# One masking instruction a quad in a two-layer graph network kernel

**Trace summary.** The page is one execution under the profiler, slowest core; times in us unless marked ns, Lnnn a source line. Parts: engine busy times, 40 slices in busy tenths (PEclk is TensorE's granted clock), DMA queues, the critical chain, the costliest instruction groups (busy, mean ns, idle before and its releaser), DMA issues. The chain is left out here.

```text
span 2144.6 us, 23756 instructions
## 1 busy us (share of the span) xinstructions
PE 1843.2 (86%) x8438; PEld 903.8 (42%) x8461; DVE 1703.3 (79%) x2417; ACT 1407.5 (66%) x2069; POOL 447.7 (21%) x262
## 2 busy tenths in 40 slices
PE   4778989899898989989798998989899897989785
PEld 1423355335443345433553344433454335543332
DVE  2787888797887988789887878889887897879713
ACT  1795668675786758766686657867488575867411
POOL 1001130231303221131302313032311313021212
PEclk9658979999899989999899998999899997999998
DMA  6321323123121232113331231212321123300000
GB/s 177 86 98 61 82 86 108 70 66 73 64 83 70 69 79 100 53 65 77 91 108 70 51 87 50 99 70 69 79 99 50 70 62 105 109 31 11 1 20 20
DMA packets 56489, 156.65 MB, mean 73 GB/s; under 512 B 9376, under 2 KB 21536, under 8 KB 56352
## 3 DMA queue, kind: packets, MB, share of 16 engines
q1 hardware_dynamic: 51888, 138.33, 21.9%
q0 software_dynamic: 4480, 16.78, 2.1%
HBM read 87.70 MB, written 17.04 MB: 49 GB/s over the span
## 5 line engine op out<-in xcount | busy, mean ns | idle before, releaser
L737 ACT ACTIVATE scores<-scores,negmax 128x1024 f32<-128x1024 f32 x512 | 586.3, 1146 | 302.4 <-DVE negmax L926 301.8
L926 DVE CUSTOM_DVE_ANT_0 scores<-SP,bias 128x1024 f32<-128x1024 f32 x512 | 613.4, 1221 | 120.8 <-PE SP L489 79.7
L895 DVE TENSOR_TENSOR ground<-ground,edge 128x1024 f32<-128x1024 f32 x512 | 654.9, 1338 | 59.9 <-ACT ground L712 59.5
L712 ACT ACTIVATE ground<-SP 128x1024 f32<-128x1024 f32 x512 | 496.8, 1028 | 218.0 <-PE SP L415 212.9
L489 PE MATMUL SP<-kst,qst 96*128 96x512 f32 x1024 | 481.7, 566 | 93.3 <-DVE negmax L926 87.7
L415 PE MATMUL SP<-qst,kst 97*128 97x512 f32 x1024 | 365.2, 465 | 19.4 <-ACT ground L712 14.0
L435 PE MATMUL GB<-ground,vals 128*32 128x512 f32 x2048 | 286.6, 633 | 52.0 <-DVE ground L895 51.5
L489 PEld LDWEIGHTS SP<-kst,qst 96*128 96x128 f32 x1024 | 209.8, 222 | 276.1 <-DVE negmax L926 183.6
L415 PEld LDWEIGHTS SP<-qst,kst 97*128 97x128 f32 x1024 | 173.6, 195 | 254.8 <-ACT ground L712 193.9
L553 PE MATMUL GB<-edge,turned 128*128 128x512 bf16 x489 | 151.3, 388 | 17.4 <-POOL x1c L1163 9.5
L1114 POOL TENSOR_SCALAR small<-mv 128x4 f32<-128x4 f32 x16 | 12.2, 764 | 715.4 <-DVE mv L866 715.4
(11 more groups left out here) (117 smaller groups left out, 2144.1 us busy)
## 6 DMA issues: line engine op xcount, KB each, us to landing
adj_n<-in_adj SPq DMA_DIRECT2D x64, 512.0 KB, 3.4
qst<-scores SPq DMA_DIRECT2D x192, 128.0 KB, 2.3
kst<-adj_t SPq DMA_DIRECT2D x128, 128.0 KB, 2.4
turned<-in_adjT SPq DMA_DIRECT2D x32, 512.0 KB, 4.8
xT<-in_xT SPq DMA_DIRECT2D x8, 1024.0 KB, 7.6
kst<-x1c SPq DMA_DIRECT2D x64, 128.0 KB, 2.4
adj_t<-in_adjT SPq DMA_DIRECT2D x16, 512.0 KB, 4.2
x1c<-in_adjT SPq DMA_DIRECT2D x16, 512.0 KB, 4.3
```

Source lines behind the costliest of these rows:

```text
L712: act.activation(probs[q % PSLOTS][:, 2 * hp:2 * hp + 2, :], SP[p % 2][:, :].rearrange("p (h n) -> p h n", h=2), ACT.Exp).then_inc(s["prob ...
L737: act.activation(scores[u % SLOTS][:, :], scores[u % SLOTS][:, :], ACT.Exp, scale=-1.0, bias=negmax[:, h, t:t + 1], accum_out=rowsum[:, h, ...
L895: dve.tensor_tensor(tile, tile, bc(edge[:, t, j % NH * HALF:(j % NH + 1) * HALF], [P, 2, HALF]), ALU.min).then_inc(s["prob_masked"], 1)
L926: dve.tensor_tensor_reduce(out=scores[u % SLOTS][:, :], in0=SP[u % 2][:, :], in1=bias[t % 2][:, :], scale=-1.0, scalar=-NEG_INF, op0=ALU.a ...
```

**Starting point.**

| | before |
|---|---|
| median of 3 runs | 2145.35 us (2138.22 to 2146.44) |
| the profiled execution | 2146.65 us |
| its span | 2144.6 us, mean granted TensorE clock 0.906 |
| TensorE (PE) busy | 1843.2 us, 86% |
| VectorE (DVE) busy | 1703.3 us, 79%, 2417 instructions |
| ScalarE (ACT) busy | 1407.5 us, 66% |
| masks, line 895 | 512, 654.9 us |

**Reference program.**

```python
q = (x @ Wq + bq).reshape(b, n, H, HD)      # b = 8, n = 1024, H = 8 heads, HD = 32
k = (x @ Wk + bk).reshape(b, n, H, HD)
v = (x @ Wv + bv).reshape(b, n, H, HD)
scores = jnp.einsum('bnhd,bmhd->bhnm', q, k) * scale
mask = (adj == 0)[:, None, :, :]
scores = jnp.where(mask, jnp.float32(-jnp.inf), scores)
attn = jax.nn.softmax(scores, axis=-1)
h = jnp.einsum('bhnm,bmhd->bnhd', attn, v).reshape(b, n, d)
h = h @ Wo + bo
# then x + h, a layer norm, and a second layer: means over the neighbours of a label,
# a gated recurrent update (sigmoid, sigmoid, tanh) and a layer norm
```

**Modification.** One `tensor_tensor` over the four heads of a quad (128x2048) stands where two over two heads each (128x1024) stood. It waits for both exponentials of the quad and raises `prob_masked` by 2.

```diff
@@ -887,13 +887,11 @@
                     dve.wait_ge(s["edge_made"], up("edge_made", 0))
                     for j in range(QUARTERS):
                         for t in range(NT):
-                            for hp in range(2):
-                                p = (j * NT + t) * 2 + hp
-                                dve.wait_ge(s["prob_made"], up("prob_made", p + 1))
-                                tile = probs[(j * NT + t) % PSLOTS][:, 2 * hp:2 * hp + 2, :]
-
-                                dve.tensor_tensor(tile, tile, bc(edge[:, t, j % NH * HALF:(j % NH + 1) * HALF], [P, 2, HALF]),
-                                                  ALU.min).then_inc(s["prob_masked"], 1)
+                            q = j * NT + t
+                            dve.wait_ge(s["prob_made"], up("prob_made", 2 * (q + 1)))
+                            tile = probs[q % PSLOTS][:, :, :]
+                            dve.tensor_tensor(tile, tile, bc(edge[:, t, j % NH * HALF:(j % NH + 1) * HALF], [P, GH, HALF]),
+                                              ALU.min).then_inc(s["prob_masked"], 2)
                             if j > 0 and t == 3:
                                 normalise(j - 1)
                             if before and j == 0 and t == 4:
```

**After the run.** The edit cost 2.2% of the run time.

| | before | after |
|---|---|---|
| median | 2141.78 us (4 runs) | 2187.33 us (4 runs) |
| ratio | | 1.0216, interval 1.0175 to 1.0258 |
| span of the profiled execution | 2144.6 us | 2181.0 us |
| mean granted TensorE clock | 0.906 | 0.897 |

What follows compares the result with a forecast made beforehand. The prediction took VectorE and TensorE as nearly balanced in the attention stages. 8 us gained from cheaper masks less 5 us lost at the stage ends made 3 us gained: 2142.5 us, between 2131 and 2153.

Steps and rivals of the forecast that it cites:

- within 0.5%: Whole kernel: the time stays within 0.5% of the kernel before, chance 0.62.
- A fused mask takes 2.24 us: VectorE masks: one instruction per quad saves 0.054 us of fixed cost, 14 us of VectorE time over 256 quads.
- A little over half of that counts, 8 us gained: Attention stages: of 14 us saved on VectorE 8 count, as TensorE has its own work in quads with projections.
- The later start costs nothing while VectorE is behind: Masks waiting for the second exponential: free within a stage, 0.65 us later at its end, 5 us lost over eight stages.
- The loop over three buffers closes in 6.2 of 6.9 us: Values product, scores to exponentials, two exponentials and mask: together 6.2 us, fitting in the 6.9 us of three quads.
- The strongest way to a slower kernel: VectorE caught up: the 0.98 us wait reaches TensorE two or three times more per stage, 20 us lost, 2157 us; slower 0.16.

**Why the kernel is slower and the prediction missed it.**

The prediction was 2142.5 us, within 2131 to 2153, "within 0.5%" likeliest. The kernel took 2187.33 us, 2.2% more than before.

**The main cause of the measured outcome.** Fused masks save little, and they end later where TensorE waits for them. Two mechanisms add up, most strongly in quads 5, 6 and 7 of the seven batches that still finish the batch before. With two masks again in these 21 of 256 quads alone the kernel took 2160.83 us (ratio 1.0063), which gives 26.5 of 45.6 us back.

- *The fused mask starts later.* It waits for the quad's second exponential, and where VectorE isn't behind (seen in quad 4 of the fourth batch) it ends 0.9 us later than the second of two masks. VectorE's idle time before masks rose from 59.9 to 129.4 us, while its masks became only 40.4 us cheaper in busy time. With GpSimd's part in the norm of the batch before all but removed from both kernels (the inverse root and most of the scaling left out), fused masks took 2155.26 us and split ones 2128.56: 1.2%, some 27 us, is left to the later start and what follows from it. This is the larger part. GpSimd's instructions for the projections run in both; their share in it wasn't isolated.
- *GpSimd's small instructions wait for the masks.* Four instructions of 128x4 elements took 4.5 us between masks of 1.15 us and 6.9 us between masks of 2.23. ScalarE waits for them before it goes on with the exponentials: 27.4 us in seven batches against 4.3. With these four moved to VectorE (a reciprocal in place of the inverse root), fused against split fell from 1.0216 to 1.0128: 0.9 points, some 19 us, uncertain by some 0.6 points, as four intervals go into it. One mask in quads 5 to 7 alone cost 0.56% with these instructions on GpSimd and 0.16% with them on VectorE. The traces give the chain only 5.5 us in the first pair of spans and 7 us in the attention stages of the second: 23 us of added wait don't all reach the end. So its share lies between some 6 and 19 us.

The traces show at which quads the time goes. The table has how much later the product with the values comes, in us from the start of the attention stage, as a mean over the second to seventh batches.

| product of quad | 4 | 7 | 9 to 16 | 19 to 29 | 31 |
|---|---|---|---|---|---|
| all masks fused against the kernel before | -0.5 | 4.7 | 2.8 | 3.3 | 4.1 |
| the same, GpSimd nearly out of the norm in both | -0.1 | 1.0 | 0.9 | 1.6 | 2.4 |
| quads 5 to 7 alone fused, against the kernel before | -0.1 | 4.2 | 2.3 | 2.3 | 2.3 |

So the loss comes at three places a stage, 0.7 to 1 us at each without the chain: behind the statistics in quad 4, at quad 18, and at quad 31. Between them nothing is lost, and nothing gained. In the pair with GpSimd nearly out of the norm this is some 17 us in seven batches; of the 24.9 us between their spans another 6 lie in the stages between, and were not traced further. At quad 18 a GpSimd instruction of 128x512 for a projection runs beside three fused masks, which take 7.76 us, and the product waits for a mask. The products of quads 17 and 18 in the fourth batch, before and then after; from the one to the other it is 2.27 us before and 3.29 after in all seven batches with projections:

```profile
976.78 1.07 PE L435 MATMUL GB<-ground,vals 128*32 128x512 f32 x8 [0.46 <-DVE ground L895]
...
979.05 1.06 PE L435 MATMUL GB<-ground,vals 128*32 128x512 f32 x8
```

```profile
995.16 1.07 PE L435 MATMUL GB<-ground,vals 128*32 128x512 f32 x8
...
998.45 1.06 PE L435 MATMUL GB<-ground,vals 128*32 128x512 f32 x8 [1.08 <-DVE ground L893]
```

The Trainium skill, page "SBUF — State Buffer", section "Who interferes with whom", says that a VectorE instruction with two SBUF inputs contends with a GpSimd instruction that reads SBUF. The trace agrees: the mask reads two SBUF tensors, and the last of the four instructions took 1.08 us in all seven batches before, where it lay in a mask, and 0.25 us in all seven after, where VectorE was idle.

**Step by step.**

- *A fused mask takes 2.24 us.* Right: 17.84 us for eight, 2.23 each, against 2.29 for two. The Trainium skill, page "VectorE: DVE Perf Modes", section "The TRN2 errata — SBUF-src ops pay a fixed extra latency per instruction", gives (N + 151) / 0.96 ns for an fp32 tensor_tensor add: by it an estimate of 1.22 and 2.29 us for one mask of 1024 and of 2048. The medians in the traces are 1.215 and 2.293 us, so they agree; but back to back, where instructions overlap, fusing two gained 0.06 us, not 0.16.
- *A little over half of that counts, 8 us gained.* Not borne out: next to nothing counts. In the last batch, which carries no projections, the first to the fourth normalisation took 48.65 us before and 48.53 after. VectorE had little to give, since TensorE and ScalarE set the same pace: where every second quad carries a projection, two quads took 6.20 us before and 6.21 after (scores at 984.46 and 990.66 us, and at 1003.87 and 1010.08, in the fourth batch).
- *The later start costs nothing while VectorE is behind, and 0.65 us at the end of a stage, 5 us in all.* **This is the step that failed.** It counted one place a stage, and there it had the size: quads 30 and 31 together lose 0.8 us in a batch with projections. It left out the two others, behind the statistics in quad 4 and at quad 18, and put all of them at 5 us, where fused masks cost some 27 us with GpSimd nearly out of the norm, and the stages with the masks grew from 773.1 to 805.3 us in the kernel as changed. A longer wait of VectorE is no loss by itself: beside the projections of the fourth batch it waited 1.45 and 1.17 us after where it had waited 0.24 and 1.10, and TensorE's pace there stayed the same.
- *The loop over three buffers closes in 6.2 of 6.9 us.* The 6.9 us are three times the 2.29 us of a quad's masks back to back; the exponentials of the last quads, cited for it, stand 2.18 us apart, which makes 6.5. The sum holds nothing else in the loop, and the norm of the batch before, with GpSimd and ScalarE in it, does stand there.
- *The strongest way to a slower kernel, 2157 us,* named the right mechanism (the wait for the second exponential reaches TensorE two or three times in each stage more) with 20 us of price, and gave a slower kernel a chance of 0.16. Its own part measured some 27 us, at three places a stage. What it had no term for is GpSimd: the idle of ScalarE before its normalisation stood in the waits of before, with 4.3 us, small enough to be passed over.

**A side cost seen, not isolated.** TensorE's clock. Where GpSimd's chain holds TensorE up for 3.50 us, the granted clock was 0.57 in the stretch that follows (fourth batch), and the first query projection took 3.44 to 3.78 us in six batches, against 1.98 before and 1.98 with two masks again in quads 5 to 7. The query projections took 76.9 us in all against 68.2. At the end of the fourth batch's attention TensorE waited 2.22 us for the last mask after, twice 1.1 to 1.2 us before. The windows of after, around the wait, the last values product, the output projection, show the granted clock in the column behind POOL:

```profile
1033.50:1036.80 3.30, 1.06 (x8) 0.16 (x8) 3.25 (x1) 0.00 (x0) 1.11 (x1) 0.98 0.71 160
1036.80:1038.80 2.00, 1.93 (x8) 0.20 (x8) 0.00 (x0) 0.00 (x0) 0.00 (x0) 0.50 0.94 213
1039.50:1043.00 3.50, 3.44 (x8) 2.81 (x9) 0.00 (x1) 0.00 (x0) 0.00 (x0) 0.50 0.91 206
```

```profile
1016.60:1017.70 1.10, 1.07 (x8) 0.16 (x8) 0.00 (x0) 0.00 (x0) 0.00 (x0) 1.00 0.85 194
```

The same eight matmuls took 1.93 us at 0.50 (1.2 GHz), and 1.07 at 1.00 (2.4 GHz) before (second fence). The output projections took 73.2 us in all against 66.0. Splitting the last four quads' masks as well left them at 72.5 us, and the kernel at 1.0045, so splitting these masks doesn't bring the clock back.

**What stays open.** With quads 5 to 7 split the kernel is still 0.6% slower, and with the last four too 0.45%. In the trace with quads 5 to 7 split the first parts are whole (300.2 us against 299.0) and some 6 us lie between the first and the fourth normalisations, at quad 18 and at the end, and 4 in the stages between. No run isolated what of this is GpSimd's projection instructions and what the clock. One mask in quads 5 to 7 alone costs only 0.56%, while splitting them gives 1.5 points back: the two mechanisms don't simply add. A part of it is seen at quads 8 and 9, where GpSimd's two large instructions (128x1024) run beside the masks: with quads 5 to 7 split and these two fused, the product of quad 9 comes 1.0 us earlier than in the kernel before. Why is not shown.

**What to carry to other kernels.**

Before merging two instructions that each release or await half a tile, count every place where the engine has caught up with its producer and a third engine waits for the result, not the end alone: each costs up to the producer's second half (here 0.7 to 1 us at three places a stage), and the merge gives back little (here 0.06 us a pair, and that only where the merged engine sets the pace). Look also for small instructions of another engine beside the merged one: here four of 128x4 went from 4.5 to 6.9 us and held three engines. A wait of 4 us in 2145 in the profile is a place to look at when the change alters what it waits beside.

**What the runs showed of the hardware that was not expected.**

- With GpSimd's part cut down, a GpSimd instruction of 128x4 elements took 0.28 us beside fused masks, where it began near the end of one, and the next took 2.1 us. At the same point of the kernel with split masks it took 4.03 us in two of seven batches and 0.63 us in the five others. In the two it outlasted three masks, in a run of twelve (14.04 us) without a pause. First the fused kernel, then the split one:

```profile
949.53 0.28 POOL L1126 TENSOR_TENSOR final<-final,row_g 128x4 f32<-128x4 f32 x1 [23.43 <-ACT final L696]
```

```profile
932.74 14.04 DVE L895 TENSOR_TENSOR ground<-ground,edge 128x1024 f32<-128x1024 f32 x12
...
937.93 4.03 POOL L1128 TENSOR_TENSOR final<-final,row_g 128x4 f32<-128x4 f32 x1 [23.69 <-ACT final L696]
```

- GpSimd slows VectorE as well: six fused masks took 2.95 us each beside GpSimd's two instructions of 128x1024, against 2.23 with GpSimd idle. Twelve split ones beside the same two took 18.08 us, 1.51 each against 1.15.
- Cutting GpSimd's part in this norm down (the inverse root and most of the scaling left out) made the kernel with split masks 0.7% faster than before (2128.56 us).
